# The causal mask of the row maxima: from step rows in the matmul to an add on VectorE

## The edit

The step rows, their construction on GpSimd and their transfers go; each query tile of M is one matmul of 99 rows over all its columns. GpSimd makes one bf16 tile `causal` with 0 and -1e30. VectorE's reduction becomes a `tensor_tensor_reduce` that adds the mask, writes the sum back to PSUM in place and gives the maximum as its accumulator output. The transfers that zeroed the two maxima rows go too, since M no longer reads them. `ident_b` becomes a strided view of `ident`, and four small tiles of the normalisation become one.

```diff
-STEP = 5
-STEPS = -(-(P - 1) // STEP)
-KSTEP = KALL + STEPS
-LOADS = {"q": 7, "k": 6}
+MASKED = -1e30
+LOADS = {"q": 6, "k": 6}
...
-        ident_b = sb("ident_b", [P, P], BF16)
-        no_max = sb("no_max", [2, P], BF16)
+        ident_b = ident[:].bitcast(BF16)[:, 1::2]
+        causal = sb("causal", [P, T + LAST["cross"]], BF16)
...
+        def causal_mask(kind, q):
+
+            c0 = T - P * (q + 1) + LAST["cross"] - LAST[kind]
+            return causal[:, c0:c0 + widths(kind)[q]]
...
-                                     (keys[KMAX:KALL, :, :], signs["minus"][0:2, :]),
-                                     (queries[KALL:KSTEP, :, :], step_q),
-                                     (keys[KALL:KSTEP, :, :], step_k[:, LAST["cross"]:LAST["cross"] + T])):
+                                     (keys[KMAX:KALL, :, :], signs["minus"][0:2, :])):
...
-                    sp.dma_start(keys[KALL:KSTEP, :, :], step_k[:, 0:T].unsqueeze(1).to_broadcast([STEPS, NH // 2, T])
-                                 ).then_inc(loaded, 16)
...
-                            if name[0] == "q" and ready is hi:
-
-                                sp.dma_start(dst[KMAX:KALL, :, :].rearrange("r h (t p) -> r (h t) p", p=P),
-                                             no_max[:].unsqueeze(1).to_broadcast([2, NH // 2 * TB, P])
-                                             ).then_inc(stack_loaded[name][part], 16)
...
-                            m0 = mask_from(at.kind, q)
-                            if m0 > 0:
-                                pe.matmul(max_scores[:, bank, c0:c0 + m0],
-                                          queries[0:KMAX, head, q * P:(q + 1) * P],
-                                          keys[0:KMAX, head, 0:m0], start=True, stop=True)
-                            last = pe.matmul(max_scores[:, bank, c0 + m0:c0 + W[q]],
-                                             queries[0:KSTEP, head, q * P:(q + 1) * P],
-                                             keys[0:KSTEP, head, m0:W[q]], start=True, stop=True)
+                            last = pe.matmul(max_scores[:, bank, c0:c0 + W[q]],
+                                             queries[0:KMAX, head, q * P:(q + 1) * P],
+                                             keys[0:KMAX, head, 0:W[q]], start=True, stop=True)
...
-            dve.wait_ge(ident_made, IDENT)
-            nc.vector.tensor_copy(ident_b[:], ident[:]).then_inc(consts_dve, 1)
...
-                            last = nc.vector.tensor_reduce(row_max[:, g % 2, c:c + 1],
-                                                           max_scores[:, part % MAX_BANKS, c0:c0 + W[q]],
-                                                           AX.X, ALU.max)
+                            tile = max_scores[:, part % MAX_BANKS, c0:c0 + W[q]]
+                            last = nc.vector.tensor_tensor_reduce(
+                                tile, tile, causal_mask(at.kind, q), 1.0, 2 * MASKED, ALU.add, ALU.max,
+                                accum_out=row_max[:, g % 2, c:c + 1])
...
-            for n, fill in enumerate(STEP_Q):
-                pool.wait_ge(consts_pool, 7 + n)
-                nc.gpsimd.affine_select(out=one_step_q, in_=one_step_q, compare_op=ALU.not_equal, fill=fill, base=-n,
-                                        pattern=[[1, P]], channel_multiplier=-STEP).then_inc(consts_pool, 1)
...
+            nc.gpsimd.memset(causal[:], 0.0).then_inc(causal_made, 1)
+            pool.wait_ge(causal_made, 1)
+            nc.gpsimd.affine_select(out=causal[:], in_=causal[:], compare_op=ALU.is_ge, fill=MASKED,
+                                    base=T - P + LAST["cross"], pattern=[[-1, T + LAST["cross"]]],
+                                    channel_multiplier=1).then_inc(causal_made, 1)
```

More of the change, by code:

```diff
@@ L52 @@
 KALL = KMAX + 2
-STEP = 5
-STEPS = -(-(P - 1) // STEP)
-KSTEP = KALL + STEPS
-STEP_Q = [2.0 ** (50 - 25 * i) for i in range(STEP)]
-STEP_K = [-2.0 ** (25 * j - 52) for j in range(1, STEP + 1)]
-LOADS = {"q": 7, "k": 6}
+MASKED = -1e30
+LOADS = {"q": 6, "k": 6}
 PARTS = {"q": (0, 1, 0, 1, 2, 0), "k": (0, 0, 1, 1, 0, 2)}
@@ L302, in block_kernel @@
         key_parts = inner[0:1, 3:5, :].bitcast(BF16).rearrange("p a (b t) -> p (a b) t", t=T)
-        step_q = inner[0:STEPS, 6, :].bitcast(BF16)[:, 0:T]
         no_bias = inner[0:3, 6, :].bitcast(BF16)[:, T:2 * T]
-        step_k = inner[0:STEPS, 7, :].bitcast(BF16)[:, 0:LAST["cross"] + T]
-        one_step_q = inner[0:STEPS, 7, :].bitcast(BF16)[:, 640:640 + P]
-        one_step_k = inner[0:STEPS, 7, :].bitcast(BF16)[:, 768:768 + P]
         signs_both = inner[0:3, 5, :].bitcast(BF16)
@@ L315, in block_kernel @@
         gelu_temp.append(gelu_temp[0])
-        q_stack = [[sb(f"q_stack_{k}{h}", [KSTEP, NH // 2, T], BF16) for h in range(2)] for k in range(2)]
-        k_stack = [[sb(f"k_stack_{k}{h}", [KSTEP, NH // 2, T], BF16) for h in range(2)] for k in range(2)]
+        q_stack = [[sb(f"q_stack_{k}{h}", [KALL, NH // 2, T], BF16) for h in range(2)] for k in range(2)]
+        k_stack = [[sb(f"k_stack_{k}{h}", [KALL, NH // 2, T], BF16) for h in range(2)] for k in range(2)]
         v_ones = [sb(f"v_ones_{k}", [P, TB, VROW]) for k in range(2)]
@@ L329, in block_kernel @@
         mean_var = sb("mean_var", [P, TB, 2])
[L330 to L333, removed]
+        norm_parts = sb("norm_parts", [P, 4, TB])
+        var_eps, rstd, mean_rstd, shift = (norm_parts[:, n, :] for n in range(4))
         qkv_loaded = sem("qkv_loaded")
@@ L340, in block_kernel @@
         consts_dve = sem("consts_dve")
+        causal_made = sem("causal_made")
         ident_made = sem("ident_made")
@@ L420, in released @@
             return out_ready, b * TB + part + 1
-        def mask_from(kind, q):
-            return 0 if q == 0 else P * q + LAST[kind]
+        def causal_mask(kind, q):
+            c0 = T - P * (q + 1) + LAST["cross"] - LAST[kind]
+            return causal[:, c0:c0 + widths(kind)[q]]
         def prob_cols(kind):
@@ L467, in rows_for_cross @@
                                      key_parts[0:1, r:r + 1, :].to_broadcast([1, NH // 2, T])).then_inc(loaded, 16)
-                    sp.dma_start(keys[KALL:KSTEP, :, :], step_k[:, 0:T].unsqueeze(1).to_broadcast([STEPS, NH // 2, T])
-                                 ).then_inc(loaded, 16)
                 elif n == 2 * NB - 1:
-                    sp.dma_start(keys[STACK:KSTEP, :, :], k_stack[0][half][STACK:KSTEP, :, :]).then_inc(loaded, 16)
+                    sp.dma_start(keys[STACK:KALL, :, :], k_stack[0][half][STACK:KALL, :, :]).then_inc(loaded, 16)
             sp.wait_ge(consts_pool, POOL_CONSTS)
@@ L583, in body @@
                             if at.n in (2, 2 * NB - 1):
-                                pe.wait_ge(cross_rows_loaded[part // (BEATS // 2)], (4 if at.n == 2 else 5) * 16)
+                                pe.wait_ge(cross_rows_loaded[part // (BEATS // 2)], (3 if at.n == 2 else 4) * 16)
                         if part == 0:
                             if at.n < 2:
-                                pe.wait_ge(const_rows_loaded[at.n], 10 * 16)
-                            if at.n == 0:
-                                pe.wait_ge(consts_dve, 1)
+                                pe.wait_ge(const_rows_loaded[at.n], 6 * 16)
                         half, head = head // (NH // 2), head % (NH // 2)
@@ L652, in body @@
                         pe.wait_ge(max_split, at.n * NG + g + 1)
-                        last = pe.transpose(d.bitcast(BF16)[:, 0:P], max_parts[:], ident_b[:])
+                        last = pe.transpose(d.bitcast(BF16)[:, 0:P], max_parts[:], ident_b)
                     elif name == "ON":
@@ L797, in split_key_bias @@
                     if n:
-                        dve.wait_ge(consts_dve, n + 1)
+                        dve.wait_ge(consts_dve, n)
                     step().then_inc(consts_dve, 1)
@@ L833, in body @@
                         W = widths(at.kind)
+                        if at.n == 0 and part == 0:
+                            dve.wait_ge(causal_made, 2)
                         dve.wait_ge(max_scores_made, at.n * BEATS + part + 1)
@@ L929, in _ @@
                                     pattern=[[-1, P]], channel_multiplier=1).then_inc(ident_made, 1)
-            for zero in (no_max[:], no_bias, one_step_q, one_step_k, step_k[:, 0:LAST["cross"]]):
-                nc.gpsimd.memset(zero, 0.0).then_inc(consts_pool, 1)
+            nc.gpsimd.memset(no_bias, 0.0).then_inc(consts_pool, 1)
             nc.gpsimd.memset(signs["minus"][:], -1.0).then_inc(consts_pool, 1)
             nc.gpsimd.memset(signs["plus"][:], 1.0).then_inc(consts_pool, 1)
-            for n, fill in enumerate(STEP_Q):
-                pool.wait_ge(consts_pool, 7 + n)
-                nc.gpsimd.affine_select(out=one_step_q, in_=one_step_q, compare_op=ALU.not_equal, fill=fill, base=-n,
-                                        pattern=[[1, P]], channel_multiplier=-STEP).then_inc(consts_pool, 1)
```

(6 more changed lines are left out.)

## What the kernel has to compute

```python
def _attn_core(q, k, v, extra_bias=None, causal_bool=False, tril_diag2_additive=False):
    w = jnp.einsum('bhqd,bhkd->bhqk', q, k) / jnp.sqrt(jnp.asarray(HD, q.dtype))
    if causal_bool:
        w = jnp.where(jnp.tril(jnp.ones((ql, kl), bool))[None, None], w, neg)
    if tril_diag2_additive:
        cm = jnp.tril(jnp.ones((ql, kl), w.dtype), k=2)
        w = w + jnp.where(cm == 0, neg, jnp.zeros((), w.dtype))[None, None]
    if extra_bias is not None:
        w = w + extra_bias[:, None, None, :]
    return jnp.einsum('bhqk,bhkd->bhqd', jax.nn.softmax(w, axis=-1), v)
# block: x += proj1(attn(ln1(x)));  x += proj2(attn(lnx(x), ctx));  x += mlp(ln2(x))
```

## Where the time went without the edit

| what | us |
|---|---|
| median of 3 runs | 1106.5 |
| the profiled execution's own time | 1106.87 |
| its span in the profile | 1105.1 |
| TensorE busy | 1025.3 (93%) |
| VectorE busy | 764.0 (69%) |
| of it, the 1024 row maxima (mean of one 480 ns) | 440.2 |
| ScalarE busy | 605.9 (55%) |
| GpSimd busy | 437.6 (40%) |

### One profiled run, no edit

The page is one execution under the profiler, slowest core; times in us unless marked ns, Lnnn a source line. Parts: engine busy times, 40 slices in busy tenths (PEclk is TensorE's granted clock), DMA queues, the critical chain, the costliest instruction groups (busy, mean ns, idle before and its releaser), DMA issues.

```text
span 1105.1 us, 20170 instructions
## 1 busy us (share of the span) xinstructions
PE 1025.3 (93%) x7104; PEld 640.6 (58%) x7104; DVE 764.0 (69%) x1898; ACT 605.9 (55%) x1154; POOL 437.6 (40%) x818
## 2 busy tenths in 40 slices
PE   5569889999999999999999999999999999999977
PEld 2245546555576656675576655675476656565545
DVE  3568758777886778767786778767786778475323
ACT  2136446555855477545855477546855575456523
POOL 5214444446253453436243453435343342325220
PEclk9789979999999999999999999999999999899989
DMA  6976466436343726336242726336342611500000
GB/s 181 131 112 104 94 115 103 78 47 92 50 82 54 98 31 111 50 64 90 49 81 54 101 31 108 54 59 93 49 79 54 83 39 55 66 18 2 10 10 19
DMA packets 58007, 77.28 MB, mean 70 GB/s; under 512 B 11813, under 2 KB 32373, under 8 KB 57846
## 3 DMA queue, kind: packets, MB, share of 16 engines
q1 hardware_dynamic: 57908, 76.00, 42.4%
HBM read 17.45 MB, written 4.19 MB: 20 GB/s over the span
## 4 chain that ended last, share of the span: by engine, by line
PE 72%; ACT 9%; DVE 7%; issue 5%; DMA 3%; POOL 2%; SPq 1%; POOLq 0%; DVEq 0%; ACTq 0%
PE dense L560 18%; PE dense L554 17%; PE pv_out L634 12%; PE scores L620 10%; PE max_scores L600 6%; PE max_scores L603 4%; PE dense L548 3%; ACT probs L727 3%; DVE row_max L838 2%; DMA q_stack<-max_rows 2%; DMA q_stack<-parts_q 2%; PE dense L657 2%; ACT inner L753 1%; SPq L519 1%; DVE stats L814 1%
## 5 line engine op out<-in xcount | busy, mean ns | idle before, releaser
L838 DVE TENSOR_REDUCE row_max<-max_scores 128x1 f32<-128x512 f32 (+6 forms) x1024 | 440.2, 480 | 90.5 <-PE max_scores L603 87.4
L727 ACT ACTIVATE probs<-scores 128x512 f32<-128x512 f32 (+3 forms) x768 | 379.2, 530 | 186.5 <-PE scores L620 180.6
L1006 POOL TENSOR_SCALAR_AFFINE_SELECT probs<-probs 128x256 f32<-128x256 f32 x512 | 210.1, 432 | 360.7 <-ACT probs L727 359.4
L620 PE MATMUL scores<-q_stack,k_stack 101*128 101x512 bf16 (+6 forms) x1024 | 267.3, 302 | 24.1 <-ACT probs L727 12.2
L600 PE MATMUL max_scores<-k_stack,q_stack 99*128 99x384 bf16 (+5 forms) x768 | 213.6, 279 | 12.5 <-DVE row_max L838 8.3
L603 PE MATMUL max_scores<-k_stack,q_stack 127*128 127x128 bf16 (+2 forms) x1024 | 184.6, 221 | 0.0
L634 PE MATMUL pv_out<-probs,v_ones 128*32 128x512 f32 (+6 forms) x2048 | 155.1, 443 | 0.0
L620 PEld LDWEIGHTS scores<-q_stack,k_stack 101*128 101x128 bf16 x1024 | 87.6, 98 | 71.4 <-ACT probs L727 34.5
L554 PE MATMUL dense<-feat_b,fc_w 128*128 128x512 f32 x256 | 123.0, 610 | 3.7 <-ACT rest_k L762 1.1
L603 PEld LDWEIGHTS max_scores<-k_stack,q_stack 127*128 127x128 bf16 x1024 | 91.6, 99 | 57.9 <-issue 27.1
L560 PE MATMUL dense<-mlp_w,inner 128*128 128x256 f32 x512 | 121.0, 382 | 3.5 <-DVE inner L917 2.3
(11 more groups left out here) (86 smaller groups left out, 1162.2 us busy)
## 6 DMA issues: line engine op xcount, KB each, us to landing
q_stack<-parts_q SPq DMA_DIRECT2D x192, 128.0 KB
k_stack<-parts_k SPq DMA_DIRECT2D x192, 128.0 KB, 5.1
x_in<-in_x SPq DMA_DIRECT2D x8, 512.0 KB, 5.6
x_in<-in_ctx SPq DMA_DIRECT2D x8, 512.0 KB, 7.7
hidden<-in_x SPq DMA_DIRECT2D x8, 512.0 KB, 6.2
out_y<-hidden SPq DMA_DIRECT2D x32, 128.0 KB, 1.7
k_stack<-inner SPq DMA_DIRECT2D x6, 208.0 KB
q_stack<-max_rows SPq DMA_DIRECT2D x64, 8.0 KB
```

The costliest lines, as they stand in the source:

```text
L620: last = pe.matmul(scores[:, part % EXP_BANKS, c0:c0 + w], keys[0:KALL, head, kb * P:(kb + 1) * P], queries[0:KALL, head, q0:T], start=Tru ...
L727: nc.scalar.activation(probs[:, head % (2 * GH), c0:c0 + w], scores[:, part % EXP_BANKS, 0:w], ACT.Exp, scale=SCALE).then_inc(exp_done, 1)
L838: last = nc.vector.tensor_reduce(row_max[:, g % 2, c:c + 1], max_scores[:, part % MAX_BANKS, c0:c0 + W[q]], AX.X, ALU.max)
L1006: nc.gpsimd.affine_select(out=v, in_=v, compare_op=ALU.is_ge, fill=0.0, base=q0 - kb * P + LAST[at.kind], pattern=[[0, 2], [1, P]], channe ...
```

## Measured

New time over old: 0.9953, so close to no change.

The changed kernel takes 1100.78 us (median of 8 runs, 1098.34 to 1102.49), the kernel before, timed beside it, 1106.34 us. The ratio is 0.9953, with a 95% interval of 0.9938 to 0.9968: about 5 us faster. The profiled execution of the changed kernel spans 1097.9 us.

A forecast was written before the change was run, and what follows sets the result against it. The prediction took TensorE as the limit where the change acts, busy 97.89 us of 100. From 1106.5 us it added 9 for VectorE's work and took off 12 for the start: 1103.5 us, range 1088 to 1128.

The forecast's parts named there:

- VectorE's added work: Row maxima on VectorE: about 10 ns more per add, read-out bounded by 144 ns or half; busy 86 to 94 of 100 us.
- TensorE gains nothing from 768 fewer matmuls: Matmuls on TensorE: merged ones stream the same columns as split ones, so nothing counted for 768 fewer.
- The start gains 12 us: First 100 us: 2 us back from GpSimd, 3 before the first scores, 7 from the maxima wait.
- GpSimd's share: At the start: about 2 us back, as GpSimd reaches the first normalised rows only after building the steps.
- That this work costs about 9 us, 1% of the attention: Attention, 900 us: TensorE runs only three banks ahead of VectorE and work bunches, so 1%, about 9 us, lost.
- The way to the other side: Crowded beats: read-out costs full 144 ns, VectorE becomes the limit, eight batches lose 4 us each: 1126.5 us.

## Looking back

### Why the prediction was right, and where a term was off

The main cause of the outcome: the transfers of the step rows left the start. With the step rows built and transferred again, and nothing else changed, the kernel took 1109.0 us against 1100.8, 8.5 us by the ratios to the kernel before, with a half width of the 95% interval of 2.4; with the transfers alone, carrying zeros, it took 1106.8. The first 8 KB of maxima, for which the first scores wait, landed 13.67 us after their issue in the kernel before, 12.95 with the step rows put back, and at most 6.7 in the changed kernel. Against that gain stands VectorE's added work: with the plain maximum in its place the changed kernel took 1094.1 us. The net is a ratio of 0.9953 (0.9938 to 0.9968).

- **TensorE gains nothing from 768 fewer matmuls, since the columns are the same: held.** With the matmuls split again the kernel took 1098.4 us against 1100.8 for the merged ones; with a plain maximum on VectorE, 1094.7 split against 1094.1 merged. Neither shows a price for the extra matmuls.
- **The start gains 12 us: about held in the sum, less so term by term.** It was put together from 2 us from GpSimd, 3 before the first scores and 7 from the wait for the maxima rows. In the traces the first matmul starts 2.0 us earlier (12.03 to 10.06), the first scores 3.6 (39.3 to 35.7) where 2 and 3 would have made 5, and the wait for the maxima rows falls by 9.0 us (9.6 to 0.6). The first exponential comes 11.5 us earlier (68.9 to 57.4), of which 9.2 are left at the first residual add (157.0 to 147.8); in the first 130 us TensorE now waits 6.6 us for the maxima's banks instead of 3.7. A kernel without step rows and zeroing transfers, but with the matmuls split and the maxima plain as before, was 11.6 us faster than the kernel before (half width 2.3); in its trace the first residual add comes at 146.5 us, 10.5 earlier. With the mask on VectorE in both kernels, the step rows alone were worth 8.5. GpSimd's share is the weak one: its 3 us of later start with the steps built had shrunk to 0.6 us at the first residual add.
- **VectorE's added work: both of its terms were mis-sized.** The prediction put 10 ns for the add and 72 to 144 ns for the read-out on each maximum, and so VectorE at 86 to 94 us busy in 100. The two instructions did appear, but the read (140 ns long) runs beside the next large instruction; together they hold the engine 45 ns longer for each maximum ((809.7 - 764.0) / 1024), and between 300 and 900 us VectorE rose from 75.0 to 79.7 in 100. Of the 45 ns, 36 are the add (mean length 516 ns instead of 480), which was put at 10 from the plain add of another row, and about 9 are left for the read. Half the fixed time, 72 ns, was still far too high for an overlapping neighbour.
- **That this work costs about 9 us, 1% of the attention: the right order, and partly luck.** The 1% was a guess laid over a load that was forecast at about twice its size or more, and the cost did not shrink with it. Three pairs of kernels give the price: 3.3 us with the step rows in both (masked 1.0030 against 1), 4.0 with split matmuls in both, 7.8 with merged ones in both. The half widths are 2 to 3 us, so the measured prices lie between 3 and 8, below the 9 forecast; the largest does not exclude 9.
- **The way to the other side**, a read-out at its full length making VectorE the limit and costing 32 us, did not come about: the read overlaps, and VectorE keeps a fifth of the middle idle.

The sum forecast was -12 + 9 = -3 us. Measured, the net was -5, by one path -8.5 for the step rows and +3.3 for VectorE's work beside them, by the other -13.0 for the changed kernel with the plain maximum and +7.8 for the mask on VectorE. What the matmuls' merging and the zeroing transfers bring lies inside these widths: with the zeroing transfers back the ratio was 0.9952 against 0.9953.

Part of the scatter is TensorE's granted clock, which differs between runs of one kernel. By an estimate with 0.6 us for 0.001 of clock, from 88 runs, the changed kernel is 4.3 us faster at the same clock (half width 0.9), the step rows cost 7.5 us (1.0) and VectorE's work 3.3, 5.4 and 7.4 us in the three pairs (about 1 each). The kernel with the zeroing transfers ran at a higher clock than the changed one (0.977 to 0.980 against 0.972 to 0.978), so they may cost about 2 us. Open is why the price of VectorE's work differs between the pairs: the longer waits for VectorE (12.1 + 3.8 us against 10.0 + 1.3 with the plain maximum) account for 4.6 us of it.

### What to carry to other kernels

Constants that are copied within SBUF at the start can cost time when they stand in the queue ahead of a small transfer that the first dependent step needs, although most of the kernel does not wait for DMA: here transfers of 2.1 MB out of 77 were worth 6 to 8 us of 1106, while in the middle TensorE was busy 98 us in 100 with them or without. Before moving work to a second engine, look at how full it is in the stretch in which it must answer: VectorE took 46 us more, at 75% busy, and the kernel paid 3 to 8 us.

### What the runs showed of the hardware

- An accumulator read of VectorE, 128 to 145 ns long, starts, where work stands queued, with the next large instruction and overlaps it; the add and the read together hold the engine 45 ns longer than a plain maximum, about 36 of them by the add's own length (516 against 480 ns in the mean).
- The fused add and maximum, with fp32 in PSUM, a bf16 mask in SBUF and its sum written back to PSUM, takes 710 ns for 512 columns; the plain maximum takes 680 and an fp32 add of PSUM and SBUF into SBUF 692. The Trainium skill's page "VectorE: DVE Perf Modes" (section "The TRN2 errata — SBUF-src ops pay a fixed extra latency per instruction") gives (N + 151) / 0.96 for an fp32 add, 691 ns for 512 columns: the plain add agrees, and the fused one is 19 ns above it.
- The first 8 KB of maxima took 13.67 us to land with the step rows' transfers issued just ahead of them and 12.95 with these put back, and at most 6.7 us in the changed kernel. The later one at 79 to 80 us took 1.87 us in the kernel before and 1.82 in the changed one.
- Among 23 runs of the kernel before on one chip, the slowest took 1107.90 us at a granted clock of 0.971 and the fastest 1102.84 at 0.980.
